# Two-layer gated cross-attention and mixture-of-experts kernel: one wait per expert on GpSimd, scatter then gather; another order in layer 0; a shorter choice and plan with the counts first

**Profiler page.** How to read it: one execution, slowest core, us unless ns; L and a number is a source line. 1 busy time by engine, 2 the same in 40 slices (tenths; PEclk the granted TensorE clock), 3 DMA queues, 4 the chain that set the end, 5 groups by cost and what they waited for, 6 DMA issues and landing times.

```text
span 613.2 us, 12665 instructions
## 1 busy us (share of the span) xinstructions
PE 540.7 (88%) x3499; PEld 474.6 (77%) x3499; DVE 377.3 (62%) x1334; ACT 264.0 (43%) x690; POOL 284.1 (46%) x352
## 2 busy tenths in 40 slices
PE   4788999986899999999999996983999999999916
PEld 2556788875899999999999985642888889888815
DVE  4664855465777777777777777683344445444436
ACT  2543343342767776777767661211232223322200
POOL 5220365541444343525343422023777777777730
PEclk9997899996999999999999998586899999999969
DMA  8612454200001010101100001131678888878658
GB/s 270 239 52 87 122 149 106 86 0 1 30 10 41 2 38 0 38 0 38 38 0 0 0 2 36 38 95 37 197 234 248 246 232 249 244 244 237 209 198 317
DMA packets 46610, 67.64 MB, mean 110 GB/s; under 512 B 8090, under 2 KB 30813, under 8 KB 46576
## 3 DMA queue, kind: packets, MB, share of 16 engines
q1 hardware_dynamic: 40176, 51.87, 27.0%
q0 software_dynamic: 6400, 15.35, 8.6%
HBM read 56.34 MB, written 12.95 MB: 113 GB/s over the span
## 4 chain that ended last, share of the span: by engine, by line
PE 74%; DMA 10%; DVE 8%; issue 3%; SPq 3%; ACT 1%; DVEq 0%; POOL 0%; POOLq 0%
PE bank L1360 15%; PE bank L1362 15%; PE bank L1361 15%; PE bank L1616 7%; DMA w_sb<-in_w 6%; PE bank L1625 6%; PE bank L1464 4%; DMA w_sb<-y_d 2%; PE bank L1607 2%; PE bank L1647 1%; PE bank L1549 1%; SPq L404 1%; PE bank L1286 1%; PE bank L1568 1%; DMA ctxT_sb<-in_ctxT 1%
## 5 line engine op out<-in xcount | busy, mean ns | idle before, releaser
L524 POOL TENSOR_SCALAR Pr<-Pr,rs,flag 128x256 f32<-128x256 f32 x128 | 69.8, 555 | 104.9 <-DVE rs L1001 104.8
L720 ACT ACTIVATE Pr<-Sm,nmx 128x256 f32<-128x256 f32 x128 | 64.0, 505 | 34.0 <-DVE nmx L995 34.0
L1616 PE MATMUL bank<-gT,w_sb 128*88 128x128 f32 x512 | 69.9, 280 | 8.6 <-DMA w_sb<-in_w 7.5
L1616 PEld LDWEIGHTS bank<-gT,w_sb 128*88 128x88 f32 x512 | 60.6, 160 | 20.4 <-ACT gT L786 12.2
L790 ACT ACTIVATE hT<-bank 88x256 f32<-88x256 f32 x64 | 24.3, 379 | 111.6 <-PE bank L1616 108.3
L1625 PE MATMUL bank<-w_sb,hT 88*128 88x256 f32 x256 | 66.2, 381 | 0.0
L995 DVE CUSTOM_DVE_ANT_0 Sm<-bank,maskb 128x256 f32<-128x256 f32 x128 | 48.7, 420 | 7.6 <-PE bank L1362 7.6
L557 POOL DMA_INDIRECT Sb<-rows_d,idx_now x48 | 46.5, 970 | 14.6 <-issue 13.1
L1625 PEld LDWEIGHTS bank<-w_sb,hT 88*128 88x128 f32 x256 | 44.0, 192 | 3.6
L978 DVE TENSOR_TENSOR PrTl<-bank,PrTh 128x512 fp32r<-128x512 f32 x64 | 43.6, 682 | 0.0
L595 ACT ACTIVATE PrTh<-bank 128x512 fp32r<-128x512 f32 x64 | 38.3, 598 | 8.6 <-PE bank L1464 8.6
(11 more groups left out here) (267 smaller groups left out, 1573.4 us busy)
## 6 DMA issues: line engine op xcount, KB each, us to landing
w_sb<-in_w SPq DMA_DIRECT2D x64, 176.0 KB
w_sb<-in_w SPq DMA_DIRECT2D x64, 160.0 KB
Sb<-score_d SPq DMA_DIRECT2D x8, 512.0 KB, 10.3
work<-y_d SPq DMA_DIRECT2D x4, 768.0 KB, 6.4
wqkv_sb<-in_wqkv SPq DMA_DIRECT2D x8, 320.0 KB, 3.0
w_sb<-in_w SPq DMA_DIRECT2D x9, 256.0 KB, 8.1
work<-in_wo SPq DMA_DIRECT2D x1, 2048.0 KB, 10.8
vo_d<-work SPq DMA_DIRECT2D x1, 2048.0 KB, 7.1
```

The costliest lines, as they stand in the source:

```text
L524: pool.tensor_scalar(Pr[:, p, c, :], Pr[:, p, c, :], rs1[:, p, c:c + 1], flag[:, b:b + 1], ALU.mult, ALU.mult).then_inc(s_P, 1)
L720: act.activation(Pr[:, p, c, :], Sm[:, p, c, :], ACT.Exp, bias=nmx1[:, p, c:c + 1], scale=-1.0, accum_out=sm1[:, p, c:c + 1]).then_inc(s_E, 1)
L1616: last = mm(bank[2 + u % 2][0:IH, i * CAP:(i + 1) * CAP], w1_sb[:, u % RING, c, i * IH:(i + 1) * IH], gT[:, u % 2, c * CAP:(c + 1) * CAP], ...
```

**Starting point.**

- time, median of 3 runs: 610.86 us
- the profiled execution, by itself: 615.0 us
- its span in the trace: 613.2 us
- granted TensorE clock, mean: 0.944 of full speed
- TensorE matmul busy: 540.7 us (88%)
- VectorE / ScalarE / GpSimd busy: 377.3 / 264.0 / 284.1 us
- chain that ended last: TensorE 74%, DMA 10%, VectorE 8%, issue 3%
- bytes moved: 67.64 MB, 110 GB/s over the span

**Computes.**

```python
x = x + tanh(g_xattn[0]) * L0_xattn(layernorm(x), ctx)     # one head, softmax over keys
x = x + tanh(g_ffn[0])   * L0_ffn(layernorm(x))            # 8 experts of 128, sigmoid gate, top 2, one shared
x = x + tanh(g_xattn[1]) * L1_xattn(layernorm(x), ctx, mask)  # 16 heads, 8 key/value heads of 128
x = x + tanh(g_ffn[1])   * L1_ffn(layernorm(x))            # 64 experts of 176, softmax gate, top 6, one shared of 352

def L1_ffn(x):                                   # cut
    probs = softmax(x @ gate_w.T)
    topk_w, topk_idx = top_k(probs, 6);  topk_w = topk_w / sum(topk_w)
    y[e] = silu(x @ w1[e]) @ w2[e]               # for each of the 64 experts
    g, u = split(x @ shared_gate_up.T, 2)
    return sum_k topk_w[k] * y[topk_idx[k]] + (silu(g) * u) @ shared_down.T
```

**Patch.** On GpSimd the gather of a later expert loses its wait for its index and now stands behind the scatter, which loses its wait for its destinations. In layer 0 GpSimd takes the first half's inverse root before it splits weights; TensorE places `attend(3)`, four folds and half of the first `up0` around the two transposes; ScalarE and VectorE reorder to suit, and the folds use other banks. Ten products on zeros stand at TensorE's start. `choose` finds the six by a replacing operation and one comparison, the plan has fewer steps, the counts stand ahead of the first shared product, and two branches around the lists go.

```diff
+FOLD_BANK = (6, 7, 6, 7, 3, 7, 3, 7)
...
+            inverse_root(1, halves=(0,))
             split13(0, 0, 0)
             split2(0, 0, 0)
-            inverse_root(1)
+            inverse_root(1, halves=(1,))
...
-            def gather(l, k, u):
-                pool.wait_ge(s_idn, l * E1 + k * GRING + u + 1)
-                passed(pool)
+            def gather(u):
                 pool.indirect_dma_start(G[u], None, rows_d,
...
             def add(l, k, u):
-                pool.wait_ge(s_dest, l * E1 + k * GRING + u + 1)
                 pool.wait_ge(s_yw, l * E1 + k * GRING + u + 3)
...
                     for u in range(GRING):
-                        gather(l, k + (u + AHEAD) // GRING, (u + AHEAD) % GRING)
                         add(l, k, u)
+                        gather((u + AHEAD) % GRING)
                 for u in range(GRING):
+                    add(l, E1 // GRING - 1, u)
                     if u + AHEAD < GRING:
-                        gather(l, E1 // GRING - 1, u + AHEAD)
-                    add(l, E1 // GRING - 1, u)
+                        gather(u + AHEAD)
...
-            for g in range(3, KVH - 1):
-                fold_evac(g)
+            fold_evac(3)
             xt_evac(1, 0)
             x_first(0)
+            for g in range(4, KVH - 1):
+                fold_evac(g)
             xt_evac(1, 1)
...
             ln_variance(0)
             x1(2)
             ln_scale(1, 0)
+            x1_stats(2)
+            xt_evac(1, 0)
+            dve.wait_ge(s_xbh, 1)
+            dve.tensor_tensor(XBl[:, 0, :, :], XT[:, :, 0:512], XBh[:, 0, :, :], ALU.subtract).then_inc(s_xbl, 1)
             x1(3)
+            x1_stats(3)
             ln_variance(1)
+            ln_scale(1, 1)
             dve.wait_ge(s_vo, KVH)
             dve.tensor_copy(vo[:, 7, :], bank[7][:, :]).then_inc(s_vo7, 1)
-            xt_evac(1, 0)
-            ln_scale(1, 1)
-            dve.wait_ge(s_xbh, 1)
-            dve.tensor_tensor(XBl[:, 0, :, :], XT[:, :, 0:512], XBh[:, 0, :, :], ALU.subtract).then_inc(s_xbl, 1)
             xt_evac(1, 1)
...
-            dve.wait_ge(s_idT, 1)
-            dve.tensor_copy(S0T[:, :], bank[6][0:NT * E0, 0:P]).then_inc(s_S0, 1)
             for h in range(2):
                 dve.wait_ge(s_vh, h + 1)
...
+            dve.wait_ge(s_idT, 1)
+            dve.tensor_copy(S0T[:, :], bank[6][0:NT * E0, 0:P]).then_inc(s_S0, 1)
...
+                own.link(dve.tensor_copy(six[:, tiles, 0:K1], top1[:, tiles, 0:K1]))
+                for j in range(4 * half, 4 * half + 4):
+                    own.mark(dve.match_replace(Eg[:, j, :], six[:, j, :], Lg[:, j, :], -3e38))
                 own.sync()
+                dve.tensor_tensor(chosen[:, :, half, :], Eg[:, tiles, :], Lg[:, tiles, :], ALU.is_lt).then_inc(s_chosen, 1)
                 own.link(dve.tensor_copy(topf1[:, tiles, :], topi1[:, tiles, :]))
-                own.mark(dve.tensor_tensor(Eg[:, tiles, :], experts1, sixth_at, ALU.is_le))
-                own.link(dve.tensor_tensor(eq1[:, tiles, :], Lg[:, tiles, :], sixth, ALU.is_equal))
-                own.mark(dve.tensor_tensor(eq1[:, tiles, :], Eg[:, tiles, :], eq1[:, tiles, :], ALU.mult))
-                own.link(dve.tensor_tensor(Lg[:, tiles, :], Lg[:, tiles, :], sixth, ALU.is_gt))
-                dve.tensor_tensor(chosen[:, :, half, :], eq1[:, tiles, :], Lg[:, tiles, :], ALU.add).then_inc(s_chosen, 1)
...
-            with dve.If(layers < 2):
-                with dve.Fori(0, more_pairs) as r:
...
+            with dve.Fori(0, more_pairs) as r:
...
+            pe.wait_ge(s_zero, 1)
+            for _ in range(10):
+                mm(bank[7][:, :], zero16[:, 0:P], zero16[:, 0:512], start=True, stop=True)
             pe.wait_ge(s_ctx, 48)
...
             fold(3)
-            attend(3)
-            for g in range(4, KVH - 1):
-                fold(g)
...
             pe.wait_ge(s_x1, 3)
-            pe.wait_ge(s_voE, KVH - 1)
+            pe.wait_ge(s_voE, 3)
             ln_turn(1, 0)
-            fold(KVH - 1)
+            attend(3)
+            pe.wait_ge(s_atev, B)
+            fold(4)
+            fold(5)
             gates0(0)
+            fold(6)
+            fold(7)
             pe.wait_ge(s_e0, 2 * B)
             pe.wait_ge(s_xbl, 1)
-            up0(0, 0, 0, first=True)
+            up0(0, 0, 0, first=True, parts=(0,))
             pe.wait_ge(s_x1, 4)
             pe.wait_ge(s_vo7, 1)
             ln_turn(1, 1)
+            up0(0, 0, 0, first=True, parts=(1,))
             gates0(1).then_inc(s_lg, 1)
...
-            shared_up(0, 0, 0)
             pe.wait_ge(s_chosen, 2)
...
             last.then_inc(s_cnt, 1)
+            shared_up(0, 0, 0)
             shared_up(1, 0, 1)
```

More of the change, by code:

```diff
@@ L169, in flamingo @@
         rank_at = sb("rank_at", [P, 8])
-        eq1 = sb("eq1", [P, NT, E1])
+        six = sb("six", [P, NT, 8])
         chosen = sb("chosen", [P, NT // 2, 2, E1])
@@ L196, in flamingo @@
         fits = sb("fits", [1, 1])
+        ones_row = sb("ones_row", [1, NT])
         plan_f = sb("plan_f", [1, 2])
@@ L423, in _ @@
             pool.memset(ones[:, :], 1.0).then_inc(s_const, 1)
+            pool.memset(ones_row[:, :], 1.0)
             pool.sem_inc(s_yw, 2)
@@ L458, in _, with inverse_root @@
                       allow_small_or_imprecise_dtypes=True).then_inc(s_const, 1)
-            def inverse_root(k):
-                for half in range(2):
+            def inverse_root(k, halves=(0, 1)):
+                for half in halves:
                     pool.wait_ge(s_ve, 2 * k + half + 1)
@@ L572, in _ @@
                 for u in range(AHEAD):
-                    gather(l, 0, u)
+                    pool.wait_ge(s_idn, l * E1 + u + 1)
+                    passed(pool)
+                    gather(u)
                 with pool.Fori(0, E1 // GRING - 1) as k:
                     for u in range(GRING):
-                        gather(l, k + (u + AHEAD) // GRING, (u + AHEAD) % GRING)
                         add(l, k, u)
+                        gather((u + AHEAD) % GRING)
                 for u in range(GRING):
+                    add(l, E1 // GRING - 1, u)
                     if u + AHEAD < GRING:
-                        gather(l, E1 // GRING - 1, u + AHEAD)
-                    add(l, E1 // GRING - 1, u)
+                        gather(u + AHEAD)
         @block.scalar
@@ L613, in fold_evac @@
                 act.wait_ge(s_vo, g + 1)
-                copy(vo[:, g, :], bank[6 + g % 2][:, :], s_voE)
+                copy(vo[:, g, :], bank[FOLD_BANK[g]][:, :], s_voE)
             def exp0(b):
@@ L641, in _ @@
                     fold_evac(1)
+                    act.wait_ge(s_w0[0], 32)
+                    copy(w13h[:, 0, :, :], w13_sb[:, 0, :, :], s_w13h)
                 else:
@@ L649, in x_first @@
                 copy(XBh[:, half, :, :], XT[:, :, half * 512:half * 512 + 512], s_xbh)
-            act.wait_ge(s_w0[0], 32)
-            copy(w13h[:, 0, :, :], w13_sb[:, 0, :, :], s_w13h)
             act.wait_ge(s_tA, B)
             copy(w2h[:, 0, :], w2_sb[:, 0, :], s_w2h)
-            for g in range(3, KVH - 1):
-                fold_evac(g)
+            fold_evac(3)
             xt_evac(1, 0)
             x_first(0)
+            for g in range(4, KVH - 1):
+                fold_evac(g)
             xt_evac(1, 1)
@@ L871, in x1, with x1_stats @@
                 dve.scalar_tensor_tensor(r, bank[4 + b % 2][:, :], tg[:, 0:1], r, ALU.mult, ALU.add).then_inc(s_x1, 1)
+            def x1_stats(b):
                 dve.wait_ge(s_x1, b + 1)
@@ L886, in _ @@
                 x1(b - 2)
+                x1_stats(b - 2)
                 norm0(b)
@@ L1085, in choose @@
                                   ALU.subtract).then_inc(s_ld1, 1)
+                own.link(dve.tensor_copy(six[:, tiles, 0:K1], top1[:, tiles, 0:K1]))
+                for j in range(4 * half, 4 * half + 4):
+                    own.mark(dve.match_replace(Eg[:, j, :], six[:, j, :], Lg[:, j, :], -3e38))
                 own.sync()
+                dve.tensor_tensor(chosen[:, :, half, :], Eg[:, tiles, :], Lg[:, tiles, :], ALU.is_lt).then_inc(s_chosen, 1)
                 own.link(dve.tensor_copy(topf1[:, tiles, :], topi1[:, tiles, :]))
-                sixth, sixth_at = (a[:, tiles, K1 - 1:K1].broadcast_to([P, 4, E1]) for a in (top1, topf1))
-                experts1 = iota64[:, :].unsqueeze(1).broadcast_to([P, 4, E1])
-                own.mark(dve.tensor_tensor(Eg[:, tiles, :], experts1, sixth_at, ALU.is_le))
-                own.link(dve.tensor_tensor(eq1[:, tiles, :], Lg[:, tiles, :], sixth, ALU.is_equal))
-                own.mark(dve.tensor_tensor(eq1[:, tiles, :], Eg[:, tiles, :], eq1[:, tiles, :], ALU.mult))
-                own.link(dve.tensor_tensor(Lg[:, tiles, :], Lg[:, tiles, :], sixth, ALU.is_gt))
-                dve.tensor_tensor(chosen[:, :, half, :], eq1[:, tiles, :], Lg[:, tiles, :], ALU.add).then_inc(s_chosen, 1)
```

(34 more changed lines are left out.)

**Estimate beforehand.** Limits: TensorE's wait for normalised tokens in layer 0, the shared down product before layer 1's experts, products and weight loads in the expert stage. Gains of 4.5, 1.5 and 1.5, about 7.5 us of 610.9, gave 603.3 us, range 598.0 to 607.5.

**Effect.** New time over old: 0.9941, so faster.

The changed kernel took 608.84 us, the median of 16 runs (604.28 to 613.38), beside 611.80 us for the kernel before in the same comparison: ratio 0.9941, 95% interval 0.9916 to 0.9965. A second comparison gave 610.02 us (14 runs) beside 611.04 us, ratio 0.9986 (0.9974 to 0.9999). The ratios leave out a run that is over 1.5% above the fastest of its kernel (here 613.38 us) and aren't the quotients of the medians. Executions of one kernel differ by 7 to 9 us here, together with the mean granted clock of TensorE: of the changed kernel's 16 runs the shortest (span 602.4 us) had a mean clock of 0.958, one of the longest (610.8 us) 0.941.

What follows compares the result with a forecast made beforehand.

Steps and rivals of the forecast that it cites:

- Layer 0: TensorE's wait for normalised tokens: the first transposes at 35, the second at about 44.5; counted 4.5 us shorter.
- What was to come back: In layer 0, some of the 5 us gain returns as score rows are copied out after the value rests; 4.5 us counted.
- The products on zeros: At TensorE's start: they fill a wait for the first load, the next step waits on ScalarE anyway; counted nothing.
- Choice, plan and counts: Before layer 1's experts: lists freed about 4 us earlier, until the shared down product is the limit; counted 1.5 us.
- The expert stage: Products and weight loads set its time, so only the tail can gain: 2 us at best, counted 1.5 us.
- The strongest way to the other side: Shared down product holds lists beyond 419, TensorE falls to its lower clock in reordered layer 0: 613 us; slower 0.05.

**Why the prediction was right or wrong.**

The main cause: the new order in layer 0 saves about 6 us, and moving the first product of the shared expert behind the counts takes most of that back. All differences in us here are by the ratios. With layer 0 alone changed the kernel took 605.49 us beside 611.04 (ratio 0.9900, 6.1 us shorter); with nothing but that product moved it took 616.81 beside 612.22 (1.0078, 4.8 us longer); with the shorter choice and plan alone 613.15 beside 612.22 (1.0005, 0.3 us). The three sum to 1.0 us shorter, and the whole change measured 0.9 and 3.6 us shorter in two comparisons (0.9986 and 0.9941). The parts add only roughly: the product's move and the shorter choice and plan in one kernel cost 6.6 us (617.57 beside 611.04, ratio 1.0108) where the two alone sum to 5.1, and putting the product back in the changed kernel gave some 3.8 us (606.75 beside 610.02, ratios to the kernel before 0.9923 and 0.9986). That the move costs shows in each of these runs; how much, to 1 or 2 us.

Layer 0, forecast 4.5 us shorter, by an earlier inverse root and by attention and fold products in TensorE's waits. These reasons held: the first half's transposes start at 34.75 (forecast 35), the second's at 44.23 (forecast 44.5). The term was too small. The expert loop starts 7.3 us earlier in the trace of the changed kernel, 6.1 in that with layer 0 alone changed. The forecast gave back 0.5 us behind the second transposes; instead the way from them to the loop fell from 13.17 to 11.76 us, 1.4 us more gained. The forecast left out the clock there: in all four traces with the old order the granted clock was 0.50 to 0.64 from 47 to 50 us, in all four with the new one 1.00 from 40 to 54. How much of the gain is the clock's wasn't separated. What was to come back, through the score rows copied out after the value rests, is small: VectorE's wait for the first loaded scores grows from 1.53 to 2.46 us. The products on zeros, counted as nothing, weren't run alone; ScalarE's tanh, which stands ahead of its copy-out of the first product, waits for the gains until 11.34 us (11.76 before), so there was little for them to gain.

Choice, plan and counts, forecast 1.5 us shorter. This is the step that failed: on the kernel before it cost 4.8 to 6.6 us instead. The prediction named the mechanism, that the product would run after the counts and the shared down product would slide until it is the limit, and then still left a gain. VectorE's sort of the lists ended 4.4 us earlier relative to the gate transposes (39.45 us behind them before, 35.06 after; 1.8 us of the gain lay ahead of the choice, in gate products at the higher clock), yet TensorE reached the lists only after the copy-out of the down product. Two things were missed in the sum. The product had cost the lists little where it stood, because it filled TensorE's wait for the choice: that it ran 1.5 us past the choice (395.1 to 396.66) came from the lower clock of that trace, in which it took 6.26 us; at the full clock it takes 3.65 us and ends first. The slack of 3.8 us that the trace showed ahead of the lists went with that clock too: with layer 0 alone changed, where the gate products ran at the full clock, the down product ended at 407.48 and its copy-out at 408.59, later than the sort (407.67), and the lists' product started at 409.86. And without the product in that wait TensorE idles 5 us, its clock falls from 2.4 to 1.2 GHz, and the counts, transposes and the start of the shared products run at the lower level. With the product put back and all else as changed, the way from the gate transposes to the lists is 35.46 us in place of 39.49, and the time 606.75 us in place of 610.02.

The Trainium skill, "TensorE: Matmul & The Clock Gate", section "Part 1: The HAM clock gate", says that the array runs at 1.2 GHz when cold and 2.4 GHz when warm, and that how many products run cold at a kernel's start changes from run to run. On the two levels these traces agree: the same two groups of gate products took 3.05 and 3.64 us in the trace before, where the granted clock fell to 0.50, and 1.97 each at 1.00 in the trace with layer 0 alone changed. No trace here shows the change from run to run at the start; the mean clock of the changed kernel's 16 runs lay between 0.941 and 0.960.

The expert stage, forecast 1.5 us shorter at its end. That the 0.30 us ahead of a GpSimd operation doesn't depend on its waits was right: a gather with no wait shows 0.30 us as well. The rest was wrong: the forecast took products and weight loads for what the stage runs on. In both kernels GpSimd goes from the first gather to the last scatter with no more than 0.31 us ahead of any operation, 164.73 us in all, so nothing in the tail could shrink unless its operations do. (The last scatter started 2.9 us behind its data in the trace before, not the 2 us that were read.) GpSimd's part of the change wasn't run by itself; that it gives nothing rests on these equal spans, 164.73 to 165.08 us in all eight traces, with and without it, and on the time with the product put back, which holds GpSimd's part and is no shorter than that of layer 0 alone (ratios 0.9923 and 0.9900). The Trainium skill, "Perfetto Trace Analysis", section "GPSIMD Engine Instruction", advises to time GpSimd by the spacing of starts; by it the cost here is 1.28 us for a gather and 1.32 us for a scatter on average, before and after, which is the rows' length and gap together.

The trace that the sum was worked on took 615.0 us, the longest of 16, with TensorE at half its clock from 382 to 395, so its waits around the choice were those of the lower clock. How they look in its other runs no trace shows; the three other traces with the old layer 0 have the lower clock in the gate products too. The sum itself is right but for a tenth: 7.5 us less than 610.86 are 603.4, not 603.3.

The strongest way to the other side was that the shared down product holds the lists beyond 419 us and that the clock falls in the reordered layer 0. The first half came true where the product alone was moved (lists at 421.46, 4.8 us slower); the second didn't come, the clock there rose.

**What to carry to other kernels.**

Work that an engine does while it waits for another costs nothing where it stands as long as it ends before the wait does, and here it also kept the clock up (1.00 with it, 0.50 without). Before moving it behind that wait, add its whole length to the chain that then holds it, and look at what its own followers (here the down product and its copy-out) will hold up. Where one engine issues operations without a wait from the first to the last of a stage, the stage is that engine's count times its spacing, whatever the chain names (here 128 operations at about 1.3 us). Before summing from one trace, set its own time beside the median, and check the granted clock in the stretch that the sum is about.

**What the runs showed of the hardware.**

From start to start a gather of 128 rows costs GpSimd 1.28 us on average, with one semaphore wait ahead of it and with none, and a scatter 1.32 us, with two waits and with one (1.24 to 1.44 for a single one in the traces before and after); 0.30 us of it lies ahead of the operation.

In all four traces with the old layer 0 the granted clock was 0.50 somewhere in the gate products of layer 1 (between 380 and 391 us); in the four with the new one it was 1.00 there. The code of the attention ahead of them is the same in all. It makes 1.8 us of the difference between the traces of the kernel before and the changed one (first gate transposes to the first step of the choice: 8.50 us before, 6.67 after). Why it is so is open, and nothing was tried on it.
